# Ternary FFN weights by one rounding on VectorE and one sign on ScalarE, with four staging buffers

**Profiler page.** How to read it: one execution, slowest core, us unless ns; L and a number is a source line. 1 busy time by engine, 2 the same in 40 slices (tenths; PEclk the granted TensorE clock), 3 DMA queues, 4 the chain that set the end, 5 groups by cost and what they waited for, 6 DMA issues and landing times. The chain is left out here.

```text
span 1883.3 us, 24169 instructions; the slowest of 8 cores (1867.6 to 1883.3 us)
## 1 busy us (share of the span) xinstructions
PE 1778.7 (94%) x9258; PEld 1063.6 (56%) x9258; DVE 772.4 (41%) x1123; ACT 440.9 (23%) x630; POOL 105.3 (6%) x86
## 2 busy tenths in 40 slices
PE   6999999999899999995488999999999999999998
PEld 2788686868587685853333444444444444444443
DVE  3212323225685867453133444334443343443342
ACT  1433333331011110101012222322223222223222
POOL 0001110001110111011100000000000000000000
PEclk9999999999999998885588999999999999999999
DMA  9754545444575655665320100011001111001000
GB/s 301 229 157 130 161 121 165 146 135 129 145 215 149 212 152 165 192 219 179 104 70 23 34 9 26 34 34 34 34 1 34 34 34 34 17 18 34 12 12 23
DMA packets 72512, 186.35 MB, mean 99 GB/s; under 512 B 6592, under 2 KB 31424, under 8 KB 72400
## 3 DMA queue, kind: packets, MB, share of 16 engines
q1 hardware_dynamic: 72400, 184.82, 32.1%
HBM read 155.44 MB, written 29.36 MB: 98 GB/s over the span
## 5 line engine op out<-in xcount | busy, mean ns | idle before, releaser
L829 PE MATMUL pb<-r,aT 128*128 128x512 fp8e4 x2048 | 458.5, 381 | 3.9 <-ACT aT L888 3.9
L323 PE MATMUL pb<-xnT,r 128*128 128x256 f32 x1920 | 434.9, 388 | 0.0
L323 PEld LDWEIGHTS pb<-xnT,r 128*128 128x128 f32 x1920 | 370.0, 194 | 53.6 <-issue 0.5
L829 PEld LDWEIGHTS pb<-r,aT 128*128 128x128 bf16 x2048 | 198.7, 98 | 234.5 <-issue 12.0
L299 PE MATMUL pb<-r,xnT 128*128 128x512 f32 x512 | 232.5, 610 | 4.8 <-DVE vS L462 4.7
L791 PE MATMUL pb<-r,ct 128*128 128x512 f32 x512 | 224.7, 597 | 8.5 <-DMA ct<-ctx_scr 8.5
L841 PE MATMUL pb<-d,hT 128*128 128x512 fp8e4 x1024 | 227.5, 381 | 1.2 <-ACT hT L888 1.2
L978 DVE SCALAR_TENSOR_TENSOR hb<-pb,su,gb 128x512 f32<-128x512 f32 x128 | 96.1, 750 | 322.9 <-PE pb L829 322.9
L505 DVE SCALAR_TENSOR_TENSOR t8b<-wst,mean,qtb 128x1024 fp8e4<-128x1024 f32 x96 | 131.7, 1372 | 96.3 <-DMA t_scr<-t8b 91.6
L841 PEld LDWEIGHTS pb<-d,hT 128*128 128x128 bf16 x1024 | 99.8, 98 | 124.7 <-issue 11.6
L791 PEld LDWEIGHTS pb<-r,ct 128*128 128x128 f32 x512 | 98.1, 192 | 127.0 <-issue 124.8
(11 more groups left out here) (81 smaller groups left out, 998.7 us busy)
## 6 DMA issues: line engine op xcount, KB each, us to landing
wst<-wf SPq DMA_DIRECT2D x192, 512.0 KB, 5.2
t_scr<-t8b SPq DMA_DIRECT2D x96, 128.0 KB, 4.8
xt<-x SPq DMA_DIRECT2D x16, 512.0 KB, 8.5
ctx_scr<-cxb SPq DMA_DIRECT2D x32, 256.0 KB, 5.5
r<-t_scr SPq DMA_DIRECT2D x2, 4096.0 KB, 17.6
ct<-ctx_scr SPq DMA_DIRECT2D x16, 512.0 KB, 4.2
x<-x SPq DMA_DIRECT2D x16, 512.0 KB, 3.7
y<-x SPq DMA_DIRECT2D x16, 512.0 KB, 2.9
```

What stands on the lines that cost most here:

```text
L323: m = t_.matmul(bank[:, sub * 256:(sub + 1) * 256], w[:, c * 1024 + mt * 128: c * 1024 + (mt + 1) * 128], xn[:, c * XW:c * XW + 256], star ...
L829: m = t_.matmul(pb[q % 3][:, 0:512], aT[:, c * 128:(c + 1) * 128], w[:, c * 4096 + j * 512:c * 4096 + (j + 1) * 512], start=(c == 0), stop ...
```

**Old kernel.**

| | us |
|---|---|
| median of 3 runs | 1911.9 (1908.52 to 1931.17) |
| the profiled execution's own time | 1884.83 |
| its span, slowest core (core 6) | 1883.3 |
| spans of the 8 cores | 1867.6 to 1883.3 |

**Task.**

```python
x = x + attn(layernorm(x), Wq, Wk, Wv, Wo)      # 16 heads of 64, blocks of 64 keys
                                                # plus 16 global keys, causal
x = x + bitlinear(silu(bitlinear(n, w_gate)) * bitlinear(n, w_up), w_down)   # n = layernorm(x)

def _weight_quant(w):
    scale = 1.0 / jnp.clip(jnp.mean(jnp.abs(w)), 1e-05)
    return jnp.clip(jnp.round(w * scale), -1.0, 1.0) / scale
def _act_quant(x):
    scale = 127.0 / jnp.clip(jnp.max(jnp.abs(x), axis=-1, keepdims=True), 1e-05)
    return jnp.clip(jnp.round(x * scale), -128.0, 127.0) / scale
```

**Modification.** Before, VectorE made a chunk ternary with two instructions: (w >= -mean/2) - 1 into a bf16 buffer, then (w > mean/2) + that into an fp8 buffer. Now VectorE computes w * (1/mean) + 3*2^22 in place, in f32, which rounds to an integer, and ScalarE takes the sign of that less 3*2^22 into the fp8 buffer. ScalarE's part stands in each slot ahead of its Q or K eviction, and it now has the wait for the store that frees the fp8 buffer. There are four staging buffers in place of three. In each slot SyncE issues the stores of the slot before ahead of the loads for the next slot.

```diff
-NST = 3
+NST = 4
...
             wst = [buf(f"wst{i}", 1024) for i in range(NST)]
-            qtb = [buf(f"qtb{i}", 1024, BF16) for i in range(2)]
             t8b = [buf(f"t8b{i}", 1024, FP8) for i in range(4)]
...
                     for si, (t, j) in enumerate(SLOTS):
                         nxt = SLOTS[si + 1] if si + 1 < len(SLOTS) else None
+                        if si:
+                            for k in tern_of.get(SLOTS[si - 1], []):
+                                store_ternary(k)
                         for k in abs_of.get(nxt, []):
                             load_weight(k)
                         for k in tern_of.get(nxt, []):
                             load_weight(NW + k)
-                        if si:
-                            for k in tern_of.get(SLOTS[si - 1], []):
-                                store_ternary(k)
...
-                    def ternary(k):
+                    def rounded(k):
                         n = NW + k
-                        w = wst[n % NST][:, :]
                         wi = k // 32
                         v.wait_ge(ws_ld[n % NST], 16 * (n // NST + 1))
-                        v.tensor_scalar(qtb[k % 2][:, :], w, tau_n[:, wi:wi + 1], 1.0,
-                                        ALU.is_ge, ALU.subtract)
-                        if k >= 4:
-                            v.wait_ge(t8_st[k % 4], 16 * (k // 4))
-                        v.drain()
-                        v.scalar_tensor_tensor(t8b[k % 4][:, :], w, tau_p[:, wi:wi + 1],
-                                               qtb[k % 2][:, :], ALU.is_gt, ALU.add,
-                                               saturate=False).then_inc(tn_ok, 1)
+                        v.tensor_scalar(wst[n % NST][:, :], wst[n % NST][:, :],
+                                        inv_w[:, wi:wi + 1], RND, ALU.mult, ALU.add
+                                        ).then_inc(tr_ok, 1)
...
                             for k in tern_of.get((t, j), []):
-                                ternary(k)
+                                rounded(k)
...
-                                v.tensor_single_scalar(tau_p, mean_w, 0.5, ALU.mult)
-                                v.tensor_single_scalar(tau_n, mean_w, -0.5, ALU.mult)
+                                v.reciprocal(inv_w, mean_w)
...
+                    def ternary(k):
+                        s.wait_ge(tr_ok, k + 1)
+                        if k >= 4:
+                            s.wait_ge(t8_st[k % 4], 16 * (k // 4))
+                        s.activation(t8b[k % 4][:, :], wst[(NW + k) % NST][:, :], AF.Sign,
+                                     bias=nrnd_c, saturate=False).then_inc(tn_ok, 1)
...
                             for k in abs_of.get((t, j), []):
                                 abs_sum(k)
+                            for k in tern_of.get((t, j), []):
+                                ternary(k)
```

More of the change, by code:

```diff
@@ L60, in build_nc @@
         u8 = r3[:, :].bitcast(FP8)
-        mean_w, tau_p, tau_n = mean3[:, 0:3], mean3[:, 3:6], mean3[:, 6:9]
+        mean_w, inv_w, nrnd_c = mean3[:, 0:3], mean3[:, 3:6], mean3[:, 6:7]
         eps_c = mean3[:, 12:13]
@@ L130, in build_nc @@
             ab3_ok = sem("ab3_ok")
+            tr_ok = sem("tr_ok")
             tn_ok = sem("tn_ok")
@@ L493, in row_sums @@
                         v.reciprocal(srec, ssum).then_inc(sm_r, 1)
-                    def ternary(k):
+                    def rounded(k):
                         n = NW + k
-                        w = wst[n % NST][:, :]
                         wi = k // 32
                         v.wait_ge(ws_ld[n % NST], 16 * (n // NST + 1))
-                        v.tensor_scalar(qtb[k % 2][:, :], w, tau_n[:, wi:wi + 1], 1.0,
-                                        ALU.is_ge, ALU.subtract)
-                        if k >= 4:
-                            v.wait_ge(t8_st[k % 4], 16 * (k // 4))
-                        v.drain()
-                        v.scalar_tensor_tensor(t8b[k % 4][:, :], w, tau_p[:, wi:wi + 1],
-                                               qtb[k % 2][:, :], ALU.is_gt, ALU.add,
-                                               saturate=False).then_inc(tn_ok, 1)
+                        v.tensor_scalar(wst[n % NST][:, :], wst[n % NST][:, :],
+                                        inv_w[:, wi:wi + 1], RND, ALU.mult, ALU.add
+                                        ).then_inc(tr_ok, 1)
                     v.memset(ones[:, :], 1.0)
                     v.memset(eps_c, 1e-5)
+                    v.memset(nrnd_c, -RND)
                     v.wait_ge(xg_ld, 16)
```

**Forecast.** TensorE was taken to set the pace in tiles 4 to 7. Waits of 6.0, about 11 and 4.7 us, 22 us in all, came off the 1911.9 us median, giving 1890 us, range 1874 to 1912.

**After the run.** New time over old: 0.9694, so faster.

The changed kernel takes 1857.19 us in the median of its 4 runs, against 1910.21 us for the kernel before (4 runs). Compared in this way the time is 0.9694 of before, 95% interval 0.9613 to 0.9775: faster by 3.1%, some 58 us. The prediction was 1890 us, 22 us less than before.

The account below looks back on a forecast made before the run.

Parts of the forecast that it names:

- the sum: Tiles 4 to 7 and behind: TensorE waits won of 6.0, about 11 and 4.7 us, 22 us in all.
- 224 us of work and waiting: VectorE's ternary work: about 132 us of second instructions and 92 us of store wait taken off, little on the path.
- the store wait: VectorE idles 91.6 us before its second ternary instruction, for stores of the fp8 buffers issued behind waiting loads.
- the 1372 ns instruction: VectorE's second ternary instruction per chunk, taken off it by the change, about 132 us in all.
- 22 us of waits: TensorE's waits for probabilities and V evictions, in tiles 4 to 7 and behind: 22 us won, all on the path.
- 16 in the tiles: Tiles 4 to 7: about 11 us from four probability waits and 4.7 us from V evictions.
- 6 behind them: Behind the last tile: the first unit's probability wait falls from 13.1 to 7.1 us, giving 6.0 us.
- The late tiles' lower clock: TensorE's clock in the late tiles: left as it is; a steadier TensorE might win a few us back.
- The 13.1 us wait: First unit behind the last tile: TensorE's probability wait, late through VectorE's chunks and V copies, should fall to 7.1 us.
- the mechanism named as the way to a slower kernel: Q and K slots: ScalarE's signs ahead of evictions pass late loads to TensorE's banks; about 1936 us, over 2% slower 0.06.
- 46: Cost in us if signs delay evictions: 1 us in each of 30 Q and K slots, 8 us at either big load.

Follow-up runs that it names:

- the queue part alone: Kernel before with stores issued ahead of loads and four staging buffers, both ternary instructions still on VectorE: 1847.87 us, 0.9713 of before.
- one half of the queue part: Kernel before with only the stores moved ahead of the loads (1852.84 us), or with only the fourth staging buffer (1852.98 us).

**Why the prediction was wrong: the stall's second price, and a wait put down to work.**

The right direction, but 22 us where about 58 were measured. The main cause of the gain is the SyncE queue: with the stores issued ahead of the loads and a fourth staging buffer, and nothing else changed, the kernel took 1847.9 us, 0.9713 of before (0.9694 to 0.9732). TensorE's waits went with it, and what the sum missed is that its clock came back as well. Point by point:

- **What bounds the part.** The prediction said that TensorE paces the four tiles in which the weights become ternary (4 to 7), and that VectorE's time counts only where TensorE waits for it. That held: by the sum VectorE was relieved of 224 us of work and waiting (165 us by the profile pages before and after, since it now waits longer for loads), and core 0's TensorE of only 29.0 us of waits.
- **The main cause.** It named the store wait correctly (stores issued behind loads that wait for a result of the current slot) but summed it with the 1372 ns instruction taken off VectorE as if both were won alike. Nearly the whole gain is the queue's. Against 1880.6 to 1907.8 us for the kernel before on their chip, the store order alone took 1852.8 us and the fourth buffer alone 1853.0 us. With only the split of the work (rounding on VectorE, sign on ScalarE) and the old queue it took 1884.7 us at best and 1910.2 in the median. With an unused instruction of VectorE's old kind put back beside each rounding, the changed kernel still took 1850.6 us. The split's own share is a few us by these runs, at the end of the last tile; the changed kernel was not timed on the same chip as the queue part alone, so its size is not settled.
- **The size of the waits.** The sum took 22 us of waits, 16 in the tiles and 6 behind them, read on core 6, and on core 6 19.6 us went. That term was about right for its core. On core 0 the waits in tiles 4 to 7 were 27.2 us (20 to 27 us on the six cores that did not dip), and 4.5 us after. Core 6 showed fewer, 16.9 us, as it ran at a granted clock of 0.81 from 735 to 860 us: its fills took 8.6 us in place of 7.1, and slower fills hide a late VectorE.
- **The step that failed.** "The late tiles' lower clock I leave as it is; a steadier TensorE might win a few us back." The clock was put at nothing, and it was not a given: it follows TensorE's stalls. Core 6 of before was at 1.00 up to a wait of 3.31 us that ended at 727 us and at 0.81 from 735 us; the changed kernel's cores stay at 1.00 there. Core 6 gained 42.2 us, of which 19.6 are waits (its waits for probabilities, V evictions, copies and transposed inputs fell from 60.0 to 40.4 us); the 22.6 us left agree with the 23 us that 120 us at 0.81 lose. Holding TensorE eight times for 28.1 us in all, with every other part of the change in place, brought the kernel back to 1902.3 us, 1.0032 of before (0.9973 to 1.0091). That run shows the causal link, though a stall is only an occasion: most stalls of 3 us bring a short drop of the clock or none, few the long dip. An estimate of the 58 us, from core 0 and that price, is 29 us of waits, 6 us of short drops, and the rest, 23 us, the long dip of the pair that was slowest. The shares are less sure than the link, since the timed runs of before that the ratio rests on have no record of each core's clock. On two other chips there is such a record: on the first, in four of four compared runs of the kernel before, its slowest core had dipped (mean clock 0.943 to 0.953) and ended at 1898.1 to 1905.6 us, and on the second chip seven runs without a dipping pair took 1880.6 to 1886.5 us and three with one 1900.8 to 1907.8.
- **The base.** The sum read its waits in an execution of 1884.8 us and took them off a median of 1911.9 us. What made the timed runs 27 us longer than the traced one was not asked; the dips are the likely answer, which the runs of before on the other chips bear out.
- **Behind the last tile.** The 13.1 us wait fell to 7.1 us, as predicted. But a new wait of 4.5 us stands ahead of it on core 0: ScalarE's copy of the probabilities came late, since it stood behind signs whose weights were loaded behind a 4 MB load. The queue needed 14.59 us to issue one of the two stores right behind that load, against 0.33 us in the median, and ScalarE waited 14.9 us. This is the mechanism named as the way to a slower kernel; it cost at most 4.5 us, once, and not 46. No wait of TensorE for a Q or K eviction shows in this part on any core.
- **The range.** It ended below at 1874 us. With the 23 us that the long dip cost core 6 taken off as well, the same sum would have given about 1867 us, and a range as wide around it would have held the measured 1857 us.

The Trainium skill, in "TensorE: Matmul & The Clock Gate", Part 1, speaks of a peak-current limiter that takes a die to 13/16 (0.8125) of the clock while three or more of its cores run dense matmuls. The 0.81 of these traces has that size; no run shows that it is the same limiter. The conditions don't match: here two cores of a die fell, not four, all eight were multiplying, and they were at 1.00 for hundreds of us before and after; the measurement decides. In "DMA: Bandwidth & Descriptors", "Anatomy of one DMA", it says that a semaphore wait of a transfer is held on the sequencer that issues it and not on the DMA engines; the traces agree, with a store that was ready from 603.5 us issued at 618.7 us, behind a load that waited.

**What to carry to other kernels.**

In a queue that waits in program order, ask of each transfer what the wait in front of it depends on: a store of a finished result should never stand behind a load that waits for an unfinished one; moving it, or one more buffer, is enough, and worth trying before work is moved between engines. Where TensorE is dense, a stall of 3 us can cost far more than 3 us by the granted clock (eight, 28.1 us in all, cost a core 38 us, and about 60 where it dipped), so count short stalls and look at the clock row behind each of them. And read waits on several cores: on a core whose clock is low, they look smaller than they are.

**What the runs showed of the hardware that was not expected.**

Behind a stall of TensorE of some 3 us the granted clock often drops to 0.50, the level of 1.2 GHz, for a few us and comes back by itself: 0.50 from 728 to 730 us and 1.00 from 731 to 735 us on core 6 of before. Eight holds cost core 0 about 11 us in this way.

Two cores (0 and 1, 2 and 3, 4 and 5, or 6 and 7) fall together to a granted clock of 0.81 for 100 us and more, after a stall of 2 to 4 us, and it costs them 20 to 30 us. It happens in some executions and not in others: in five of eight with the stalls put in, three of ten of the kernel before on the same chip and four of four on another, one of the seven with one half of the queue part, none of the four with both halves. It can also come with no stall just ahead of it (cores 4 and 5, 44 to 203 us, in the changed kernel's profiled execution, where TensorE had been busy without a gap for over 20 us). Why two cores, and why only sometimes, stays open; it wasn't tried.
